# Last attention: scores over four 32-row quarters, a whole tile at a time, with new orders on TensorE, VectorE and ScalarE

### What is the reference?

```python
q = rms_norm(x @ w_q.T + b_q, g_q).reshape(b, -1, HEADS, HEAD_DIM)
k_img = rms_norm(ctx_img @ w_k_img.T + b_k_img, g_k_img).reshape(b, -1, HEADS, HEAD_DIM)
v_img = (ctx_img @ w_v_img.T + b_v_img).reshape(b, -1, HEADS, HEAD_DIM)
...
s = jnp.einsum('bqhd,bkhd->bhqk', q, k) * SCALE
p = jax.nn.softmax(s, axis=-1)
return jnp.einsum('bhqk,bkhd->bqhd', p, v)
...
out = (txt_x + img_x).reshape(b, -1, DIM)
return out @ w_o.T + b_o
```

### Which lines change?

The keys of the last attention are laid out for 32-row quarters with two heads in each: eight matmuls of 256 columns, two for each of four quarters, write all four banks of a tile in one go (`quarters`). So a half `c` now holds other heads (`h` in `values`), and `kz3` is half as large. The scores of tile t+1 are issued as one group after the last subtraction of tile t. The lists of the three engines are written anew as one `tile_step` (the first attention keeps its order in functions of its own, left out here).

```diff
-        kz3 = late[:, 0:4096].rearrange("p (s j h n) -> p s j h n", s=KR, j=2, h=4)
+        kz3 = late[:, 0:2048].rearrange("p (s j h n) -> p s j h n", s=KR, j=2, h=2)
...
                 for h in range(8):
-                    sp.dma_start(kz[HD * h:HD * (h + 1), t % KR, :, h % 4, :], ctx_cols[HD * h:HD * (h + 1), t, :, :]
+                    sp.dma_start(kz[HD * h:HD * (h + 1), t % KR, :, h % (4 if A == 0 else 2), :], ctx_cols[HD * h:HD * (h + 1), t, :, :]
...
+                def tile_step(t):
+                    exp(t, 1, t % 2)
+                    if t:
+                        o_evac(t - 1)
+                    evac(t, 1)
+                    if t + 1 < NT:
+                        exp(t + 1, 0, (t + 1) % 2)
+                        cols_evac(t)
+                        evac(t + 1, 0)
+
+                if A == 0:
+                    for t0 in range(0, NT, 2):
+                        body(t0, t0 == 0, t0 == NT - 2)
+                else:
+                    exp(0, 0, 0)
+                    evac(0, 0)
+                    for t in range(NT):
+                        tile_step(t)
+                    for t in range(4):
+                        row_out(7, t)
...
+                def tile_step(t):
+                    if t % 2 and t >= 3:
+                        tile_stats(7, t - 3, sem("resid6"))
+                    if t:
+                        denominators(t - 1)
+                        norm(t - 1, (t - 1) % 2)
+                    if t + 1 < NT:
+                        row_maxima(t + 1, 0, (t + 1) % 2)
+                        subtract(t + 1, 0, (t + 1) % 2)
+                        row_maxima(t + 1, 1, (t + 1) % 2)
+                    else:
+                        norm_rows(7, xs3, 0, 4)
+                    if t:
+                        add_out(t - 1, (t - 1) % 2)
+                    if t + 1 < NT:
+                        subtract(t + 1, 1, (t + 1) % 2)
+
+                if A == 0:
+                    for t0 in range(0, NT, 2):
+                        body(t0, t0 == 0, t0 == NT - 2)
+                    add_out(NT - 2, 0)
+                else:
+                    row_maxima(0, 1, 0)
+                    subtract(0, 1, 0)
+                    for t in range(NT):
+                        tile_step(t)
                     norm_rows(7, xs3, 4, 12)
...
+                def quarters(t, r0, r1):
+
+                    if r0 == 0:
+                        pe.wait_ge(sem(f"att.k{t % KR}"), 8 * 16 * ((t0n + t) // KR + 1) - (7 * 16 if t % KR < KD else 0))
+                    pe.wait_ge(sem("att.subbed"), n0 + NC * t)
+                    for j in range(2):
+                        for r in range(r0, r1):
+                            op = mm(ps[:, r, 2 * P * j:2 * P * (j + 1)], cols(xt_all, t)[32 * r:32 * r + 32, j, :],
+                                    kz[32 * r:32 * r + 32, t % KR, j, :, :].rearrange("p h k -> p (h k)"),
+                                    start=True, stop=True, tile_position=(32 * r, 0))
+                    op.then_inc(sem("att.scored"), (r1 - r0) // 2)
+
+                return scores if A == 0 else quarters
...
                     for k in range(8):
-                        b, g = k // 4, k % 4
-                        op = mm(ps[32 * g:32 * g + HV, 6, (2 * c + b) * P:(2 * c + b + 1) * P], vaug[:, u, 8 * c + k, :],
-                                probs_t[:, b, g * P:(g + 1) * P], start=True, stop=True, tile_position=(0, 32 * g))
+                        if A == 0:
+                            b, g = k // 4, k % 4
+                            h = 8 * c + k
+                        else:
+                            j, b, e = k // 4, k // 2 % 2, k % 2
+                            g = 2 * j + e
+                            h = 8 * j + 2 * (2 * c + b) + e
+                        q = h % 4
+                        op = mm(ps[32 * q:32 * q + HV, 6, h // 4 * P:(h // 4 + 1) * P], vaug[:, u, h, :],
+                                probs_t[:, b, g * P:(g + 1) * P], start=True, stop=True, tile_position=(0, 32 * q))
                     op.then_inc(sem("att.pv"), 1)
...
-                for t in range(NT):
-                    u = t % 2
-                    if t + 1 < NT and (t or A == 3):
-                        scores(t + 1, 0, 1 - u)
-                    if A == 3 and t == 0:
-                        query_sums(NT - 2)
-                        upto(pe, "qkv.mean", 2)
-                    if t:
-                        values(t - 1, 1, 1 - u)
-                    if A == 3 and t >= 2:
-                        project_out(t - 2)
-                    turn(t, 0, u)
-                    if t:
-                        turn_rows(t - 1)
-                    if t + 1 < NT:
-                        scores(t + 1, 1, 1 - u)
-                    values(t, 0, u)
-                    turn(t, 1, u)
-                    if A == 3 and t == NT - 1:
-                        pe.wait_ge(sem("att.subbed"), 2 * NC * NT)
-                        turn_x(7, xs3, 0)
-                        turn_x(7, xs3, 1)
-                    if A == 3 and t:
-                        turn_out(t - 1, 1 - u)
...
+                def last_attention():
+                    scores(0, 2, 4)
+                    query_sums(NT - 2)
+                    upto(pe, "qkv.mean", 2)
+                    turn(0, 0, 0)
+                    for t in range(NT):
+                        u = t % 2
+                        if t + 1 < NT:
+                            scores(t + 1, 0, 4)
+                        values(t, 0, u)
+                        if t:
+                            turn_out(t - 1, 1 - u)
+                        turn(t, 1, u)
+                        if t:
+                            project_out(t - 1)
+                        if t + 1 < NT:
+                            values(t, 1, u)
+                            turn_rows(t)
+                            turn(t + 1, 0, 1 - u)
+                    turn_x(7, xs3, 0)
+                    turn_x(7, xs3, 1)
                     last_logits(0, 2)
-                values(NT - 1, 1, 1)
-                if A == 3:
-                    project_out(NT - 2)
+                    values(NT - 1, 1, 1)
                     last_logits(2, 4)
-                turn_rows(NT - 1)
-                if A == 3:
+                    turn_rows(NT - 1)
                     last_logits(4, 6)
                     turn_out(NT - 1, 1)
                     last_logits(6, 8)
                     project_out(NT - 1)
...
                 if t == 10:
-                    scores_of(3)(0, 0, 0)
+                    scores_of(3)(0, 0, 2)
             query_sums(NT - 4)
             upto(pe, "qkv.out", NT)
             attention(3)
```

More of the change, by code:

```diff
@@ L913, in body @@
                         before = not (first and u == 0)
-                        if A == 3 or before:
+                        if before:
                             exp(t, 0, u)
@@ L923, in body @@
                             act.activation(kdec[:, 1:2], kdec[:, 0:1], ACT.Exp, scale=-1.0).then_inc(sem("dec.exp"), 1)
[L924 to L928, removed]
                 if A == 0:
@@ L932, in attention @@
                     first_rows(8, NT)
-                for t0 in range(0, NT, 2):
-                    body(t0, t0 == 0, t0 == NT - 2)
-                if A == 3:
-                    row_out(7, 2)
-                    row_out(7, 3)
+                def tile_step(t):
[17 more added lines that the diff above has]
+                        row_out(7, t)
                 cols_evac(NT - 1)
@@ L1369, in body @@
                             norm(t - 1, 1 - u)
[L1370 to L1376, removed]
-                    if not first:
-                        tile_stats(1 if A == 0 else 7, t0 - 2, sem(f"resid{L}"))
-                for t0 in range(0, NT, 2):
-                    body(t0, t0 == 0, t0 == NT - 2)
-                if A == 3:
+                        weight_scale(t)
+                        decay_step(t)
+                        find_valid(t)
+                    if not first:
+                        tile_stats(1, t0 - 2, sem("resid0"))
+                def tile_step(t):
[23 more added lines that the diff above has]
+                        tile_step(t)
                     norm_rows(7, xs3, 4, 12)
-                add_out(NT - 2, 0)
                 if A == 0:
@@ L1854, in scores @@
                     wait(pe, sem("att.subbed"), n0 + NC * t + c - 1)
[L1855 to L1858, removed]
+                    for b in range(2):
+                        mm(bank(2 * c + b).rearrange("p (h k) -> p h k", h=4), ident_bf[:, :],
+                           causal_bf[:, :].unsqueeze(1).to_broadcast([P, 4, P]), start=True, stop=False)
                     for b in range(2):
@@ L1861, in scores @@
                                 kz[64 * b:64 * b + 64, t % KR, c, :, :].rearrange("p h k -> p (h k)"),
-                                start=(A != 0), stop=True, tile_position=(64 * b, 0))
```

(27 more changed lines are left out.)

### What does the profiler show before the change?

One profiled execution on the slowest core, in us unless ns is written; L12 is line 12 of the kernel. 1 busy time (PEld: TensorE's weight loads), 2 busy tenths in 40 slices (PEclk: granted clock), 3 DMA queues, 4 the chain that ended last, 5 costly groups with the idle time before them and its releaser, 6 DMA issues. The chain is left out here.

```text
span 857.2 us, 15776 instructions
## 1 busy us (share of the span) xinstructions
PE 732.7 (85%) x4485; PEld 481.0 (56%) x4493; DVE 584.8 (68%) x1364; ACT 413.9 (48%) x904; POOL 353.3 (41%) x587
## 2 busy tenths in 40 slices
PE   4999986888864699889999888999988899999970
PEld 2555543444432467767788566666666456666640
DVE  6899997878769678763222576788887675444435
ACT  3666665777750134322577355766663133333320
POOL 4010751556657432276377453121214741333340
PEclk9999999999995699689999979999997899999995
DMA  7563219999018980535454361100004221222208
GB/s 267 170 211 99 62 60 307 315 298 309 15 59 339 329 239 1 203 124 167 113 160 142 105 221 30 23 20 22 10 19 176 97 93 36 85 87 86 79 29 294
DMA packets 90173, 117.80 MB, mean 137 GB/s; under 512 B 12214, under 2 KB 80473, under 8 KB 88811
## 3 DMA queue, kind: packets, MB, share of 16 engines
q1 hardware_dynamic: 82602, 99.80, 38.1%
q0 software_dynamic: 6768, 16.86, 5.5%
q10 hardware_dynamic: 720, 0.14, 0.1%
HBM read 56.09 MB, written 58.43 MB: 134 GB/s over the span
## 5 line engine op out<-in xcount | busy, mean ns | idle before, releaser
L897 ACT ACTIVATE probs_t<-ps 128x1024 f32<-128x1024 f32 x64 | 65.5, 1024 | 70.3 <-PE ps L1877 70.3
L1152 ACT ACTIVATE ctx_cols<-ctx_cols 128x256 f32<-128x256 f32 x54 | 22.5, 417 | 120.6 <-DVE ctx_cols L1731 120.6
L1300 DVE TENSOR_REDUCE row_max<-ps 128x8 f32<-128x1024 f32 x64 | 77.4, 1209 | 1.4 <-PE ps L1860 1.2
L1731 DVE TENSOR_TENSOR ctx_cols<-ps,ctx_rows 128x512 f32<-128x512 f32 x54 | 37.3, 691 | 59.9 <-PE ps L2360 59.7
L1306 DVE TENSOR_TENSOR work<-ps,row_max 128x1024 f32<-128x1024 f32 x64 | 76.9, 1202 | 1.2
L657 POOL DMA_INDIRECT y_rows<-ctx_cols,w2d x38 | 37.6, 990 | 86.2 <-DMA y_rows<-ctx_cols,w2d 47.1
L1877 PE MATMUL ps<-ident,work 128*128 128x128 f32 x512 | 70.0, 280 | 3.0 <-ACT work L891 1.0
L2360 PE MATMUL ps<-early,xt 128*128 x152 | 71.5, 593 | 0.0
L1877 PEld LDWEIGHTS ps<-ident,work 128*128 128x128 f32 x512 | 56.7, 142 | 16.3 <-ACT work L891 10.3
L2382 PEld LDWEIGHTS ps<-early,ctx_cols 128*128 128x128 f32 x216 | 40.9, 191 | 33.4 <-issue 25.4
L2382 PE MATMUL ps<-early,ctx_cols 128*128 (+1 forms) x216 | 55.8, 381 | 4.0 <-ACT ctx_cols L1157 4.0
(11 more groups left out here) (340 smaller groups left out, 1857.7 us busy)
## 6 DMA issues: line engine op xcount, KB each, us to landing
x_rows<-pad_row SPq DMA_DIRECT2D x1, 17415.0 KB, 67.8
work<-x_rows SPq DMA_DIRECT2D x77, 129.0 KB, 2.1
x_rows<-pad_row SPq DMA_DIRECT2D x1, 7740.0 KB, 35.2
x_rows<-pad_row SPq DMA_DIRECT2D x1, 7611.0 KB, 93.2
early<-in_w3st SPq DMA_DIRECT2D x8, 512.0 KB, 6.4
work<-y_rows SPq DMA_DIRECT2D x16, 256.0 KB, 2.9
early<-y_rows SPq DMA_DIRECT2D x8, 512.0 KB, 7.5
late<-in_w2u SPq DMA_DIRECT2D x1, 2304.0 KB, 8.7
```

The source lines that it names most:

```text
L897: act.activation(probs_t[:, :, :], ps[:, 4:6, :], ACT.Copy).then_inc(sem("att.evac"), 1)
L1300: dve.tensor_reduce(row_max[:, u, 8 * c:8 * c + 8], scores(c), AX.X, ALU.max).then_inc(sem("att.max"), 1)
L1731: dve.tensor_tensor(s3[:, i % 2], bank(i % 2), b_up[:, e], ALU.add).then_inc(sem("m3.sum"), 1)
```

### What were the times without the change?

| what | value |
|---|---|
| median of 3 runs | 859.1 us (858.47 to 861.2) |
| the profiled execution | 858.99 us, span 857.2 us |
| last attention, first to last score matmul | 518.5 to 630.1 us |
| engines busy, 560 to 580 us | PE 19.76, DVE 16.48, ACT 14.02 of 20 us; granted clock 1.00 |
| engines busy, 640 to 660 us (the end of this attention and what follows) | PE 15.93, DVE 15.48, ACT 9.23 of 20 us; granted clock 0.88 |
| one tile, from the copy at 559.37 us to the same copy at 566.40 us | 7.03 us |

### Did it help?

Slower: a run takes 0.71% more time than it did.

| | kernel before | changed kernel |
|---|---|---|
| median | 860.67 us (853.87 to 865.06, 20 runs) | 865.96 us (860.62 to 873.87, 20 runs) |
| ratio, with 95% interval | | 1.0071 (1.0048 to 1.0095) |
| span of the profiled execution | 857.2 us | 863.2 us |
| one tile, copy of the turned half to the next such copy | 7.03 us | 7.41 us |

The kernel became slower by 0.7%, about 6 us by the ratio (the medians differ by 5.3 us; the ratio leaves out the one run of 873.87 us, which counts as slow). TensorE's busy time over the whole run fell from 732.7 to 725.8 us all the same.

The account below looks back on a forecast made before the run. The prediction took a serial chain between TensorE and ScalarE as the bound, growing from 7.03 to 7.32 us a tile. It summed 859.1 + 4.4 - 0.7 = 862.8 us, range 855.5 to 870.

Parts of the forecast that it names:

- these two steps: Last attention's tile loop: copy of bank 6 (0.60 us) and row turn (0.60 us) precede the next tile's first turn.
- TensorE would be relieved of about 1.06 us of scores a tile: TensorE, last attention: four quarters side by side score a whole tile in about one half's 1.06 us.
- scores and values would leave the chain: Last attention's tile loop: scores, values and projection fit beside ScalarE's work, off the serial chain.
- the loop of copy, exponential and turn for both halves: TensorE and ScalarE, last attention: serial loop with copy of bank 6 and row turn, 7.32 us a tile against 7.03.
- their terms: Pieces of the tile loop: copies 1.02, exponentials 1.05, turns 1.09 and 0.89, copy of bank 6 0.60, row turn 0.60 us.
- the end of the stage would win back 0.7 us: End of the last attention: the projection of the last tile but one comes earlier, winning back an estimated 0.7 us.
- a growth of 3.7 us (4.4 less 0.7): Whole kernel: about 15 tile periods grow by 0.29 us each, 4.4 us in all, less 0.7 us at the end.
- The strongest way to the other side: Tile loop: pieces overlap by some 0.1 us each, tile about 6.7 us, kernel about 854 us; chance of faster 0.23.

### Why was the prediction right, and where it missed?

The main cause of the slowdown is one order on TensorE: the new list puts the row turn (`turn_rows`), which needs ScalarE's copy of bank 6, ahead of the next tile's turn (`turn`); in the kernel before it stood behind. ScalarE makes that copy behind the next tile's exponential, as it did before, so the turn now waits for copy and row turn though its own exponential is done. A tile of the last attention grew from 7.03 to 7.41 us, 5.8 us over the 14 tiles between the second and the last, where the kernel lost about 6 us (ratio 1.0071, 1.0048 to 1.0095). With nothing but the next turn moved ahead of that row turn, a tile took 6.57 us and the kernel 854.85 us, 0.9941 of the kernel before (0.9905 to 0.9977).

- That the chain would tighten by these two steps: right. The chain of waits after the change holds the copy (0.59 us) and the row turn (0.65 us), and TensorE idles 0.88 us a tile for the copy, where about 1 us was forecast. With the copy made twice a tile grew by a further 0.63 us, so the copy lies on the path with its whole length.
- That TensorE would be relieved of about 1.06 us of scores a tile: about right. A whole tile's scores took 1.08 us in the chain, where one half's had taken 1.06. With the old scores in the new lists they took 1.92 us, so the quarters save 0.84 us.
- That scores and values would leave the chain, since ScalarE's copy and exponential run beside them: right, but with little to spare. The weight loads of the turn behind them waited up to 0.3 us for that exponential. With the old scores back, 0.84 us longer, a tile grew by only 0.49 us, so some 0.35 us lay beside ScalarE's work. The list of the chain can mislead here: it names the scores, since the small turn behind them ended at 579.36 us and the exponential at 579.34.
- That the loop of copy, exponential and turn for both halves, with the copy of bank 6 and the row turn added, would sum to 7.32 us a tile: mis-sized a little, it took 7.41. So the growth per tile was 0.38 us, not 0.29. With the short waits between them the copy of bank 6, the row turn with the turn behind it, the first half's copy with the exponential behind it, and the second turn each took 0.04 to 0.08 us more than their terms; the second half's copy and the exponential behind it took 1.96 us instead of 2.07, as the copy of bank 6 starts before the exponential has ended.
- That the end of the stage would win back 0.7 us, by an earlier projection of the last tile but one: the size came out, 0.8 us between the last tile's first copy and the last addition to x. The addition of the last tile but one follows that copy by 4.1 us, before the change by 7.8; that this won the 0.8 us was not tested.
- The start of the stage was not in the sum, and there the forecast missed. In the profiled execution the first tile took 2.3 us longer than before (14.82 us against 12.54). Most of this goes with the clock. In that stretch the granted clock was 0.50, the lower of its two levels (1.2 and 2.4 GHz), from 528 to 534 us and again from 538 to 540, and a whole tile's scores took 2.09 us at it, against 1.15 at 1.00; before the change it was down to 0.60 and 0.54 from 532 to 536 us only. With the new lists and the old, longer scores the clock was 1.00 throughout, and the stretch took 12.69 us. So at least 2.1 of the 14.82 us go with the lower clock; why it fell there stays open.

The forecast was a growth of 3.7 us (4.4 less 0.7), the measured one is about 6. The forecast is short by 1.4 us in the tiles and by 2.3 us at the start; the rest of the profiled execution happened to be 1.3 us shorter than before, so that the number came this near is in part luck.

The strongest way to the other side, pieces overlapping by 0.1 us each until a tile took 6.7 us, did not come about. It counted an overlap twice: the exponential stood in the sum with 1.05 us from the chain, where its instruction took 1.14. The 6.57 us with the row turn moved came from the order, not from such overlaps.

A plausible misreading of the profile before is to take TensorE, busy 19.76 of 20 us, for the limit, and to expect its saved work in the time. The Trainium skill, page "Perfetto Trace Analysis", section "Identifying the Most-Contended Engine", advises optimizing the engine with the highest occupancy first, but warns that for TensorE the busy share of matmuls does not tell how close it is to its limit, and points to that of the weight loads. The trace agrees with the warning: the weight loads were busy 12.51 of the same 20 us. Here TensorE's matmul work did shrink, and the kernel became slower until its list was reordered: the measurement says that occupancy shows where work is, and the chain whether removing it counts.

### What carries over to other kernels?

When two engines hand one tile to and fro, sum the loop piece by piece in the order of the new lists before removing work from the busier engine: shorter work there is lost where the list waits next. Work that only finishes a tile (here the row turn) should stand in a list behind the work that lets the next tile start, above all when it waits for another engine; moving one such call by one place was worth 0.84 us a tile here, more than the 0.49 us that the faster scores gave in the same lists. A long wait of a third engine (VectorE, 12.2 us) may be a consequence: it shrank to 2.9 us when the order was mended, with nothing done for it.

### What did the runs show of the hardware?

Here quarters paid only with all four in flight. The first tile's scores are issued by halves, two quarters at a time, and a later tile's four at once; both from the timeline of the changed kernel, at a granted clock of 1.00:

```profile
525.03 1.13 PE L1900 MATMUL ps<-late,xt_all 32*128 32x256 f32 x8 [0.19 <-ACT xt_all L1130]
...
547.53 1.15 PE L1900 MATMUL ps<-late,xt_all 32*128 32x256 f32 x16
```

Two quarters took 1.13 us, four took 1.15 us for twice the work, and one half of 64-row scores, the same work as two quarters, had taken 1.13 us in the timeline before. So issued two quarters at a time, as the first tile's are, they gain nothing here, and it is the whole-tile order that buys them. Other ways to split a tile were not run. The sixteen weight loads of four quarters cost next to nothing: with them the matmuls took 1.15 us, with the eight of two quarters 1.13.

TensorE's granted clock was 1.00 from 560 to 640 us in the changed kernel, which waits 0.88 us a tile for the copy of bank 6. With the copy doubled, and that wait at 1.51 us, it fell in some tiles only: TensorE was busy 0.49 us of 562 to 564 us, and from 564 to 568 us the clock was 0.54 and 0.61, between its two levels on average. The same happened from 622 to 626 us (0.55 and 0.60). In between, from 568 to 622 us, it stayed at 1.00 with the same wait in every tile. That the longer wait lets the clock fall is thus likely but not shown.
